# Outer butterfly sums and con sums on GpSimd, and a different order ahead of batch 0

## The chip, the core and the metric

One core of a Trainium2 chip runs the whole program in one launch. The metric is the device time in microseconds (us). In the rows PE is TensorE, DVE is VectorE, ACT is ScalarE, POOL is GpSimd and SP is SyncE, which here only issues transfers.

## The reference

A transformer block on 8 sequences of 512 tokens with 256 features. The feed-forward part has butterfly transforms of ten stages on 1024 hidden features, before and after the gelu.

```
def butterfly(y, weights, dim):                 # weights: (stages, dim/2, 2, 2)
    for stage in range(weights.shape[0]):
        s = 2 ** stage
        a, b = halves of y at distance s        # y reshaped to (nb, 2, s)
        w = weights[stage].reshape(dim // (2 * s), s, 2, 2)
        na  = w[..., 0, 0] * a + w[..., 0, 1] * b
        nb2 = w[..., 1, 0] * a + w[..., 1, 1] * b
        y = stack([na, nb2])
    return y
...
h = xn @ W_exp + b_exp
h = gelu(butterfly(h, up_weights, 1024) + up_bias)      # exact gelu
h = butterfly(h, down_weights, 1024)
y = h @ W_con + b_con + down_bias
...
xn = layernorm(x)
x = x + attention(xn) + ffn(xn)      # 16 heads of 16, rotary embedding, softmax
```

## The kernel before

The butterflies are linear, so they are folded into the weights once, ahead of the batches: the up butterfly into `w_up`, the down butterfly into `w_down`. The seven inner stages (distance below 128) are a matrix for each block of 128 features, built on GpSimd (`inner_up`, `inner_down`) and applied by TensorE. The three outer stages (distance 128, 256, 512) join whole blocks: each is eight sums of a near and a far block, with one weight per partition. That is 24 sums of 128x257 for the up side (`outer_ops(0)`, between `fold_a` and `fold_b`) and 24 of 128x256 for the down side (`outer_ops(1)`, between `con_a` and `con_b`, called con sums here). ScalarE multiplies the far block into a small ring, and VectorE multiplies the near block and adds, in one instruction (L825 for the up side, L817 for con). A folded weight is split into a head and a tail of reduced precision, the tail being the difference.

Attention runs twice over the scores. Layout A (`layout_a`, L1032) gives TensorE scores with queries on partitions, of which VectorE takes row maxima (`maxima`, L695). The maxima are transposed (L946), negated (`shift_parts`, L706 and L708) and sent by SyncE into the stack of q and k rows, so that layout B (`layout_b`, L1044) gives shifted scores with keys on partitions; ScalarE takes their exponentials (L543) and TensorE multiplies them with v (L1053). A batch has 32 steps; each step has one unit of A (two matmuls of 512 columns, in a ring of three banks), one unit of B, on odd steps one product with v, and one dense task from the table `DENSE` in one shared bank: v (L955), up (L966), x transposes (L933) and q/k products (L940) of the next batch, out, con (batch 0 alone, L989: the down side's inner matrix times the con sums), down (L977). Layout A runs `LEAD` = 12 units ahead of B.

Every engine has its own instruction queue, written out by hand in order; semaphores join them. Ahead of batch 0 come the first normalisation, q/k products and rotation, the outer sums, eight units of layout A, the back transposes of the folded up weights into `ps_back` (L1099), their heads on ScalarE (L620) and tails on VectorE (L877), and four more units of A. In batch 0 VectorE does the 24 con sums in steps 2 to 17 (table `CON`), each after a product of ScalarE (L587). The normalisation of the next batch is its statistics in step 1 (L637 to L643), a power on GpSimd (`guess`, L438), and the small products and the scaling in step 3 (L649 to L658); the rotation is in steps 8 to 14, half on VectorE (L672 to L687), half on GpSimd (L428, L432).

Of the kernel before, what the change touches and what calls it, by code (L numbers as in the profile page):

```python
# [37 lines left out]
ALU = mybir.AluOpType  # L38
# [85 lines left out]
def bank_of(task):  # L124

    return BANK.get(task, 0)

# [14 lines left out]
def build(nc, x, w_nat_d, columns, w_path, w_exp_b, w_con_d, tables, rows_d, out):  # L142
    ctx = ExitStack()
    with ctx:
# [51 lines left out]
        con_tmp = sb("con_tmp", [P, 3, EMB])  # L196
# [6 lines left out]
        def cut(start, words):  # L203
# [31 lines left out]
        nat_head, nat_split, up_mixed, up_evac, outer_mul, outer_sum = map(  # L235
            sem, ("nat_head", "nat_split", "up_mixed", "up_evac", "outer_mul", "outer_sum"))
        con_mul, con_sum, con_head, con_folded = map(sem, ("con_mul", "con_sum", "con_head", "con_folded"))
# [50 lines left out]
        def outer_ops(t):  # L288
# [3 lines left out]
            made, i = [0] * HC, 0  # L292
            for n in range(OUTER):
                s = OUTER - 1 - n if t else n
                old, new, far = bufs[n % 2], bufs[(n + 1) % 2], 2 ** s
                before, made = made, [0] * HC
                for q in range(4):
                    a = q // far * 2 * far + q % far
                    z = a + far
                    for half in range(2):  # L300
# [4 lines left out]
                               before[a], before[z])  # L305
                        i += 1
                        made[dst] = i

        def con_ops(s):

            return [op for op in outer_ops(1) if sum(CON[:s]) <= op[0] < sum(CON[:s + 1])]

# [78 lines left out]
        def _(pool):  # L391
# [19 lines left out]
            def inner_down():  # L411

                pool.wait_ge(path_in[1], 32)
                pool.wait_ge(max_done, 2 * SUMS_DONE)
                for n in range(1, INNER):
                    if n > 1:
# [4 lines left out]
                                            ALU.mult).then_inc(path_down, 1)  # L421

# [40 lines left out]
            def batch(b, first, last):  # L463
                for what in POOL_ORDER:
                    if what == "norm3" and not first:
                        normalise(GROUPS * b - 1, 3)
                    elif what == "guess" and not last:
# [12 lines left out]
            inner_up()  # L480
            inner_down()
            pool.wait_ge(col_in, 16)
# [12 lines left out]
        def _(act):  # L495
# [118 lines left out]
            for i, _, far, _, (_, weight), _, made in outer_ops(0):  # L614
                need(act, outer_sum, max(made, i - 2))
# [554 lines left out]
```

## Time and profile before

| | |
|---|---|
| median of 3 runs | 773.5 us (771.91 to 775.87) |
| the profiled execution | 781.43 us, span 779.5 us |
| mean granted TensorE clock | 0.95 |
| busy of the span: PE, DVE, ACT, POOL | 89%, 72%, 59%, 21% |

Times in the rows below are from the span's start. A granted clock of 1.00 is 2.4 GHz, 0.50 is 1.2 GHz. A row of the timeline merges instructions of one kind that follow each other; an idle time in brackets is that of the engine before them, with what ended it. A row of busy times by stretch has the stretch, its length, the busy time (and count of instructions) of PE, its weight loads, DVE, ACT and POOL, the mean granted clock, the busy share of the DMA engines and their GB/s. A row of a group by line has the busy time and the mean ns of one, then the engine's idle time before such instructions.

### The profile page before, as it was taken

How to read it: one execution, taken by the hardware profiler on the slowest of the kernel's cores; microseconds unless marked ns; L12 is line 12 of the kernel's file. 1: busy time of each engine (PE TensorE's matmuls, PEld its weight loads, DVE VectorE, ACT ScalarE, POOL GpSimd, SP SyncE). 2: the span in 40 equal slices, each digit the busy share in tenths (PEclk: the TensorE clock that was granted, in tenths of full speed). 3: DMA queues.
4: the chain of work that ended last, by engine and by line, in shares of the span. 5: the costliest groups of instructions: out<-in, count | busy, mean ns of one | idle time of the engine just before them, and what ended most of it. 6: DMA issues, size and time to landing. Idle time of an engine off the chain costs nothing.

```text
span 779.5 us, 13348 instructions
## 1 busy us (share of the span) xinstructions
PE 696.5 (89%) x4240; PEld 416.5 (53%) x4240; DVE 564.1 (72%) x1044; ACT 457.3 (59%) x818; POOL 166.6 (21%) x115
## 2 busy tenths in 40 slices
PE   3379988989999999989999999999999999999986
PEld 2235444655556555655556555564555555654564
DVE  3889796678876888678866988677856988667522
ACT  2624666735765567736774567636764567646760
POOL 4030141111521032201511042202411051200130
PEclk9757887999999999999999999999999999999998
DMA  8330002410043002410152003410251004210100
GB/s 337 135 126 1 2 7 76 150 42 2 22 156 92 33 1 108 149 41 1 60 155 79 6 1 110 147 41 1 95 161 43 2 2 140 93 41 3 52 5 27
DMA packets 31332, 53.47 MB, mean 69 GB/s; under 512 B 2997, under 2 KB 16821, under 8 KB 30021
## 3 DMA queue, kind: packets, MB, share of 16 engines
q1 hardware_dynamic: 18864, 39.90, 15.0%
q10 hardware_dynamic: 12436, 13.17, 5.0%
q8 instruction: 17, 0.28, 0.2%
q14 instruction: 15, 0.11, 0.0%
HBM read 14.72 MB, written 4.19 MB: 24 GB/s over the span
## 4 chain that ended last, share of the span: by engine, by line
PE 56%; DVE 16%; ACT 9%; issue 9%; DMA 5%; SPq 3%; DVEq 1%; POOL 0%; ACTq 0%; POOLq 0%
PE banks L977 12%; PE banks L966 10%; PE banks L1053 10%; PE banks L1032 7%; PE banks L940 7%; DVE row_max L695 6%; PE banks L1044 5%; DMA stack<-shift 4%; ACT arena L543 2%; PE banks L955 2%; SPq L353 2%; ACT L550 1%; ACT arena L550 1%; ACT qk_raw L532 1%; ACT L543 1%
## 5 line engine op out<-in xcount | busy, mean ns | idle before, releaser
L543 ACT ACTIVATE arena<-banks 128x512 f32<-128x512 f32 x512 | 275.9, 598 | 164.9 <-PE banks L1044 163.2
L695 DVE TENSOR_REDUCE row_max<-banks 128x1 f32<-128x512 f32 x512 | 324.1, 677 | 46.4 <-PE banks L1032 45.1
L1032 PE MATMUL banks<-stack 48*128 48x512 f32 x512 | 157.5, 514 | 27.8 <-DVE row_max L695 16.2
L1053 PE MATMUL banks<-arena 128*32 128x512 f32 x1024 | 139.2, 616 | 0.0
L1044 PE MATMUL banks<-stack 50*128 50x512 f32 x512 | 128.2, 421 | 6.8 <-DMA stack<-shift 3.5
L1032 PEld LDWEIGHTS banks<-stack 48*128 48x128 f32 x512 | 62.9, 191 | 110.9 <-DVE row_max L695 51.5
L966 PEld LDWEIGHTS banks<-xT_now,w_up 128*128 128x128 f32 x768 | 97.3, 192 | 42.0 <-DVE shift L708 10.7
L966 PE MATMUL banks<-xT_now,w_up 128*128 128x256 f32 x768 | 110.5, 294 | 5.5 <-DVE shift L708 2.6
L977 PEld LDWEIGHTS banks<-w_down,g_parts 128*128 128x128 f32 x768 | 96.3, 196 | 28.3 <-issue 24.5
L977 PE MATMUL banks<-w_down,g_parts 128*128 128x256 f32 x768 | 102.6, 291 | 8.5 <-DVE g_parts L776 7.6
L517 ACT ACTIVATE arena<-banks,gelu_bias 128x256 f32<-128x256 f32 x128 | 53.7, 471 | 63.4 <-PE banks L966 63.4
L740 DVE TENSOR_TENSOR arena<-banks,arena 128x256 f32<-128x256 f32 x32 | 13.6, 425 | 94.9 <-PE banks L977 94.9
L1044 PEld LDWEIGHTS banks<-stack 50*128 50x128 f32 x512 | 58.8, 190 | 19.2 <-ACT arena L543 11.5
L451 POOL TENSOR_TENSOR arena<-arena,o_inv 128x256 f32<-128x256 f32 x32 | 20.1, 629 | 206.9 <-DVE o_inv L760 206.9
L428 POOL TENSOR_TENSOR qk_parts<-qk_raw,cos_sin 128x1024 f32<-128x1024 f32 x14 | 33.6, 2397 | 132.7 <-DVE qk_parts L672 132.7
L940 PE MATMUL banks<-xT,w_qkv 128*128 128x512 f32 x192 | 54.9, 426 | 4.9 <-ACT arena L517 1.8
L940 PEld LDWEIGHTS banks<-xT,w_qkv 128*128 128x128 f32 x192 | 35.8, 198 | 30.0 <-ACT qk_raw L532 9.2
L443 POOL TENSOR_TENSOR g_parts<-arena,g_parts 128x1024 fp32r<-128x1024 f32 x16 | 38.9, 2433 | 60.2 <-DVE g_parts L771 60.2
L1053 PEld LDWEIGHTS banks<-arena 128*32 128x32 f32 x1024 | 20.3, 108 | 44.3 <-issue 33.9
L432 POOL TENSOR_TENSOR qk_parts<-qk_parts 128x1024 f32<-128x1024 f32 x14 | 33.2, 2372 | 44.2 <-DVE qk_parts L687 44.2
L459 POOL TENSOR_TENSOR arena<-arena,per_col 128x1024 f32<-128x1024 f32 x8 | 19.0, 2373 | 105.2 <-DMA arena<-x_d 105.2
L532 ACT ACTIVATE qk_raw<-banks,per_row 128x512 f32<-128x512 f32 x28 | 19.3, 689 | 33.0 <-PE banks L940 33.0
(85 smaller groups left out, 562.1 us busy)
## 6 DMA issues: line engine op xcount, KB each, us to landing
stack<-qk_parts SPq DMA_DIRECT2D x128, 192.0 KB
xT_now<-xT SPq DMA_DIRECT2D x8, 1024.0 KB, 7.4
arena<-x_d ACTq DMA_DIRECT2D x8, 512.0 KB, 3.6
out_d<-arena ACTq DMA_DIRECT2D x16, 256.0 KB, 3.2
x_in<-x_d ACTq DMA_DIRECT2D x7, 512.0 KB, 7.1
stack<-shift SPq DMA_DIRECT2D x128, 4.0 KB
fold_b<-w_exp_b_d SPq DMA_DIRECT2D x1, 1028.0 KB, 12.1
con_a<-w_con_d ACTq DMA_DIRECT2D x1, 1024.0 KB, 4.8
```

Of the source, the lines that this page charges most:

```text
L428: nc.gpsimd.tensor_tensor(qk_slot(t, TAIL), qk_raw[:, :, :], sin_b[:, None, :].broadcast_to([P, 2, SEQ]), ALU.mult).then_inc(rope_pool, 1)
L432: nc.gpsimd.tensor_tensor(qk_slot(t, TAIL), qk_slot(t, AGAIN), qk_slot(t, HEAD), ALU.subtract).then_inc(rope_pool, 1)
L443: nc.gpsimd.tensor_tensor(g_parts[:, 1, :HC // 2, :], g_raw[:, :HC // 2, :], g_parts[:, 0, :HC // 2, :].bitcast(F32), ALU.subtract).then_i ...
L517: nc.scalar.activation(g_raw[:, k, :], ps_d[:, j * 2 * P:(j + 1) * 2 * P], ACT.Identity, bias=gelu_bias[:, k:k + 1]).then_inc(raw_up, 1)
L543: nc.scalar.activation(probs[:, kb % 2, 2 * pair + parity, :], ring_b[:, u % RING_B, :], ACT.Exp, scale=SCALE).then_inc(exp_done, 1)
L695: nc.vector.reduce_max(row_max[:, g % 2, parity, pair, qb:qb + 1], ring_a[:, u % RING_A, :], AX.X).then_inc(max_done, 1)
L940: mm = nc.tensor.matmul(ps_d[:, :], w_qkv[:, w, c, i * P:(i + 1) * P], xT[:, a, c, :], start=(c, w, a) == (0, 0, 0), stop=(c, w, a) == (EC ...
L966: mm = nc.tensor.matmul(ps_d[:, j * 2 * P:(j + 1) * 2 * P], w_up[:, w, c, k * P:(k + 1) * P], xT_now[:, a, c, tok], start=(c, w, a) == (0, ...
L977: mm = nc.tensor.matmul(ps_d[:, 0:EMB], g_parts[:, a, k, tok], w_down[:, w, k, :], start=(k, w, a) == (0, 0, 0), stop=(k, w, a) == (HC - 1 ...
L1032: nc.tensor.matmul(ring_a[:, u % RING_A, :], stack[r:r + PROD, g, 0, slot, qb * P:(qb + 1) * P], stack[r:r + PROD, g, 1, slot, :], start=T ...
L1044: nc.tensor.matmul(ring_b[:, u % RING_B, :], stack[r:r + STACK, g, 1, slot, kb * P:(kb + 1) * P], stack[r:r + STACK, g, 0, slot, :], start ...
L1053: mm = nc.tensor.matmul(ps_o[32 * i:32 * i + 2 * HD, :], v_ones[:, kb, head_of(g, i), :], probs[:, kb % 2, i, :], start=kb == 0, stop=kb = ...
```

## The change

- Up side: VectorE keeps the first 14 outer sums. For the last ten, ScalarE multiplies both blocks, the near one into the destination, and GpSimd adds the far one to it.
- Con side: all 24 sums move to GpSimd. For the first 12 (`CON_EARLY`) ScalarE multiplies both blocks ahead of batch 0; for the last 12 GpSimd multiplies the near block itself, and ScalarE multiplies the far ones in steps 0 to 5, ahead of the step's exponentials. The ring of far products has seven places instead of three, behind `fold_b`.
- Layout A is nine units ahead when batch 0 begins, and does two units a step in steps 0 to 2.
- The x of batch 1 is loaded, and its statistics taken, ahead of batch 0; its guess stands between con sums on GpSimd. The first batch's normalisation comes ahead of the weight split on VectorE.
- TensorE's back transposes follow the ninth unit of layout A instead of the eighth, and no longer precede the first transposed maximum.

```diff
-CON = (0, 0, 1, 0, 1, 2, 1, 2, 1, 2, 1, 1, 2, 2, 2, 2, 2, 2)
+CON = (2, 2, 2, 2, 2, 2)
 AHEAD = 14
-SUMS_DONE = (2 * 4 * OUTER - AHEAD + 1) // 2 + 1
+CATCH_UP, EARLY = 4, 1
+CON_EARLY, CON_BEFORE, CON_RING = 12, 14, 7
...
+def ahead(s, first):
+
+    def end(s):
+        return min(SLOT + EARLY + CATCH_UP * (s + 1) // 2, LEAD + s + 1) if first else LEAD + s + 1
+
+    return range(end(s - 1), end(s))
...
+        def summed(engine, count):
+
+            if count > AHEAD:
+                engine.wait_ge(outer_late, count - AHEAD)
+            elif count > 0:
+                engine.wait_ge(outer_sum, count)
...
             def inner_down():
                 pool.wait_ge(path_in[1], 32)
-                pool.wait_ge(max_done, 2 * SUMS_DONE)
...
+            def outer_sums(ops):
+
+                pool.wait_ge(outer_sum, AHEAD)
+                for i, _, _, new, _, _, _ in ops:
+                    pool.wait_ge(outer_near, i + 1 - AHEAD)
+                    pool.wait_ge(outer_mul, i + 1)
+                    nc.gpsimd.tensor_tensor(new, new, outer_slot(i)[:, 0:EMB + 1], ALU.add).then_inc(outer_late, 1)
+
+            def con_sums(ops):
+
+                for i, near, _, new, (weight, _), made, _ in ops:
+                    if i >= CON_EARLY:
+                        need(pool, con_sum, made)
+                        nc.gpsimd.tensor_scalar(new, near, weight, None, ALU.mult).then_inc(con_near, 1)
+                    pool.wait_ge(con_near, i + 1)
+                    pool.wait_ge(con_mul, i + 1)
+                    nc.gpsimd.tensor_tensor(new, new, con_tmp[:, i % CON_RING, :], ALU.add).then_inc(con_sum, 1)
...
             guess(0)
             inner_up()
+            outer_sums(list(outer_ops(0))[AHEAD:])
+            con_sums(list(outer_ops(1))[:CON_EARLY])
             inner_down()
+            con_sums(list(outer_ops(1))[CON_EARLY:CON_BEFORE])
+            guess(1)
+            con_sums(list(outer_ops(1))[CON_BEFORE:])
...
                 for s in range(STEPS):
-                    if s == 0 and first:
-                        load_x(1)
...
-                    exps(b, s)
                     if first:
                         con_products(con_ops(s))
+                    exps(b, s)
...
-                for i, _, far, _, (_, weight), _, made in ops:
+                for i, near, far, new, (near_weight, weight), made, free in ops:
                     if i == 0:
                         act.wait_ge(con_in, 16)
-                    need(act, con_sum, max(made, i - 2))
-                    nc.scalar.activation(con_tmp[:, i % 3, :], far, ACT.Copy, scale=weight).then_inc(con_mul, 1)
+                    need(act, con_sum, max(made, free, i + 1 - CON_RING))
+                    nc.scalar.activation(con_tmp[:, i % CON_RING, :], far, ACT.Copy, scale=weight).then_inc(con_mul, 1)
+                    if i < CON_EARLY:
+                        nc.scalar.activation(new, near, ACT.Copy, scale=near_weight).then_inc(con_near, 1)
...
-            for i, _, far, _, (_, weight), _, made in outer_ops(0):
-                need(act, outer_sum, max(made, i - 2))
+            for i, near, far, new, (near_weight, weight), made, free in outer_ops(0):
+                summed(act, max(made, i - 2, free if i >= AHEAD else 0))
                 nc.scalar.activation(outer_slot(i), far, ACT.Copy, scale=weight).then_inc(outer_mul, 1)
+                if i >= AHEAD:
+                    nc.scalar.activation(new, near, ACT.Copy, scale=near_weight).then_inc(outer_near, 1)
+
+            con_products(list(outer_ops(1))[:2])
+            summed(act, OUTER_OPS)
+            act.dma_start(x_in[:, :, :], x[1].rearrange("(t p) e -> p t e", p=P)).then_inc(x_in_sem, 16)
+            con_products(list(outer_ops(1))[2:CON_EARLY])
             act.wait_ge(up_back, 1)
...
             norm_stats(0, lambda: None)
+            norm_apply(0)
             split_nat(w_qkv[:, :, :, 0:2 * EMB], w_nat[:, :, 0:2 * EMB], 1)
-            norm_apply(0)
...
-            outer_sums(ops[:AHEAD])
+            outer_sums(list(outer_ops(0))[:AHEAD])
             split_nat(w_qkv[:, :, :, 2 * EMB:], w_nat[:, :, 2 * EMB:3 * EMB], 2)
             for unit in range(SLOT):
                 maxima(0, unit)
-                outer_sums(ops[AHEAD + 2 * unit:AHEAD + 2 * unit + 2])
             shift_parts(FRONT_DENSE, 0, ps_dense[0])
-            dve.wait_ge(outer_sum, OUTER_OPS)
+            for unit in range(SLOT, SLOT + EARLY):
+                maxima(0, unit)
+            norm_stats(1, lambda: None)
+            summed(dve, OUTER_OPS)
...
-            for unit in range(SLOT, LEAD):
-                maxima(0, unit)
             batch(0, True, False)
...
-            pe.wait_ge(outer_sum, OUTER_OPS)
+            transpose_max(0, 0, ps_dense[0])
+            for unit in range(SLOT, SLOT + EARLY):
+                layout_a(0, unit)
+            summed(pe, OUTER_OPS)
...
-            transpose_max(0, 0, ps_dense[0])
-            for unit in range(SLOT, LEAD):
-                layout_a(0, unit)
             pe.wait_ge(folded, 2)
```

VectorE from the weight split of v to the start of batch 0, before. `row_max` rows are maxima, the rows that write `fold_b` and `arena` are outer sums, `w_up` is the tail of the folded weight.

```order
L831 TENSOR_TENSOR w_qkv<-w_nat,w_qkv 128x2x256
L695 TENSOR_REDUCE row_max<-banks 128x1 x2
L825 SCALAR_TENSOR_TENSOR arena<-fold_b,per_row,x_in 128x257 x2
...
L825 SCALAR_TENSOR_TENSOR fold_b<-arena,per_row,x_in 128x257 x2
L695 TENSOR_REDUCE row_max<-banks 128x1 x6
L706 TENSOR_SCALAR shift<-banks 16x128
L708 SCALAR_TENSOR_TENSOR shift<-banks,shift 16x128
L874 TENSOR_TENSOR gelu_bias<-fold_b,per_row 128x8
L877 TENSOR_TENSOR w_up<-banks,w_up 128x1024 x2
L695 TENSOR_REDUCE row_max<-banks 128x1 x10
```

The same place now:

```order
L868 TENSOR_TENSOR w_qkv<-w_nat,w_qkv 128x2x256
L740 TENSOR_REDUCE row_max<-banks 128x1 x16
L753 TENSOR_SCALAR shift<-banks 16x128
L755 SCALAR_TENSOR_TENSOR shift<-banks,shift 16x128
L740 TENSOR_REDUCE row_max<-banks 128x1 x2
L682 BN_STATS stats<-x_in 128x6 x4
L686 BN_AGGR mean_var<-stats 128x2 x4
L688 TENSOR_SCALAR ln_tmp<-mean_var 128x4
L912 TENSOR_TENSOR gelu_bias<-fold_b,per_row 128x8
L915 TENSOR_TENSOR w_up<-banks,w_up 128x1024 x2
```

The ten sums between the maxima are gone, the statistics of batch 1 stand ahead of the tails, and the maxima behind the tails belong to batch 0's own steps.

GpSimd from the up side's inner products (`path_up`) to the first rotation (`qk_parts`), before, with `ln_tmp` the guess of batch 1:

```order
L408 TENSOR_TENSOR path_up<-path_up 128x1024
L420 TENSOR_TENSOR arena<-arena 128x32
...
L420 TENSOR_TENSOR mix_down<-mix_down,arena 128x1024
L483 TENSOR_TENSOR per_col<-per_col 128x256
L485 TENSOR_TENSOR per_col<-per_col 128x256
L438 TENSOR_TENSOR ln_tmp<-ln_tmp 128x4
L428 TENSOR_TENSOR qk_parts<-qk_raw,cos_sin 128x2x512
```

The same place now (the pair of L452 and L455 stands ten times behind the guess):

```order
L425 TENSOR_TENSOR path_up<-path_up 128x1024
L445 TENSOR_TENSOR arena<-arena,x_in 128x257 x2
L445 TENSOR_TENSOR fold_b<-fold_b,x_in 128x257 x8
L455 TENSOR_TENSOR con_b<-con_b,fold_b 128x256 x8
L455 TENSOR_TENSOR con_a<-con_a,fold_b 128x256 x4
L436 TENSOR_TENSOR arena<-arena 128x32
...
L472 TENSOR_TENSOR ln_tmp<-ln_tmp 128x4
L452 TENSOR_SCALAR con_a<-con_b,per_row 128x256
L455 TENSOR_TENSOR con_a<-con_a,fold_b 128x256
...
L522 TENSOR_TENSOR per_col<-per_col 128x256
L462 TENSOR_TENSOR qk_parts<-qk_raw,cos_sin 128x2x512
```

Twenty-two adds now stand ahead of the down side's inner products, and two pairs ahead of batch 1's guess. The other ten pairs stand between that guess and the rotation.

## Rows read from the trace of the kernel before

**Rows 1.** Busy times by stretch, first v product to the next batch's: batches 0, 1.

```profile
64.70:172.03 107.33, 95.83 (x525) 55.60 (x524) 80.49 (x149) 66.17 (x124) 19.62 (x11) 0.86 0.15 50
172.03:258.28 86.25, 81.30 (x528) 48.48 (x524) 66.08 (x124) 53.35 (x94) 20.09 (x12) 1.00 0.21 69
```

**Rows 2.** The same view: second v to con or out (batches 0, 1), con to up 5.

```profile
68.70:114.40 45.70, 40.10 (x205) 21.68 (x203) 39.62 (x72) 29.71 (x62) 9.67 (x5) 0.84 0.01 1
174.90:208.80 33.90, 32.31 (x202) 18.00 (x202) 29.30 (x55) 20.97 (x42) 9.47 (x7) 1.00 0.01 2
114.40:134.90 20.50, 16.45 (x68) 8.45 (x64) 12.76 (x23) 14.45 (x25) 3.57 (x3) 0.75 0.21 78
```

**Rows 3.** The same view: two stretches of batch 0.

```profile
80.00:87.00 7.00, 6.85 (x22) 3.24 (x23) 4.46 (x9) 2.78 (x6) 0.00 (x0) 0.51 0.01 2
121.00:131.00 10.00, 9.74 (x35) 5.34 (x35) 6.63 (x13) 6.12 (x14) 2.26 (x2) 0.50 0.19 69
```

**Rows 4.** Groups by line in batch 0 (64.7 to 172): VectorE's con sums.

```profile
L817 DVE SCALAR_TENSOR_TENSOR con_b<-con_a,per_row,con_tmp 128x256 f32<-128x256 f32 x16 | 7.6, 505 | 3.2 <-ACT con_tmp L587 3.1
L817 DVE SCALAR_TENSOR_TENSOR con_a<-con_b,per_row,con_tmp 128x256 f32<-128x256 f32 x8 | 7.1, 920 | 0.0
```

**Rows 5.** Timeline of batch 0: start, us, engine, line, what.

```profile
91.63 2.41 POOL L428 TENSOR_TENSOR qk_parts<-qk_raw,cos_sin 128x1024 f32<-128x1024 f32 x1 [23.30 <-DVE qk_parts L672]
92.60 2.11 DVE L817 SCALAR_TENSOR_TENSOR con_a<-con_b,per_row,con_tmp 128x256 f32<-128x256 f32 x2
...
108.69 2.93 PE L966 MATMUL banks<-xT_now,w_up 128*128 128x256 f32 x12 [2.35 <-DVE shift L708]
```

**Rows 6.** Timeline from the first guess to batch 0's first v product.

```profile
6.47 1.03 POOL L438 TENSOR_TENSOR ln_tmp<-ln_tmp 128x4 f32<-128x4 f32 x1 [3.37 <-DVE ln_tmp L643]
...
9.33 0.15 DVE L649 TENSOR_TENSOR ln_tmp<-ln_tmp 128x4 f32<-128x4 f32 x1
...
33.54 3.30 ACT L616 ACTIVATE x_in<-fold_b,per_row 128x257 f32<-128x257 f32 x8
...
38.39 1.29 DVE L695 TENSOR_REDUCE row_max<-banks 128x1 f32<-128x512 f32 x2 [1.15 <-PE banks L1032]
...
48.34 3.67 DVE L695 TENSOR_REDUCE row_max<-banks 128x1 f32<-128x512 f32 x6
...
51.00 3.67 PE L1099 MATMUL banks<-ident,fold_b 128*128 128x128 f32 x16
...
54.71 1.02 ACT L620 ACTIVATE w_up<-banks 128x1024 fp32r<-128x1024 f32 x1 [8.12 <-PE banks L1099]
54.72 0.39 ACTq L560 DMA_DIRECT2D x_in<-x_d  x1
...
55.77 2.36 DVE L877 TENSOR_TENSOR w_up<-banks,w_up 128x1024 fp32r<-128x1024 f32 x2
...
58.77 1.99 PE L1032 MATMUL banks<-stack 48*128 48x512 f32 x3 [2.74 <-DVE row_max L695]
...
64.70 2.93 PE L955 MATMUL banks<-w_qkv,xT_now 128*128 128x256 f32 x12
```

**Rows 7.** Timeline of GpSimd: inner products of the down side, bias sums.

```profile
49.77 3.12 POOL L420 TENSOR_TENSOR arena<-arena 128x32 f32<-128x32 f32 x5 [33.20 <-DVE row_max L695]
...
55.06 0.73 POOL L483 TENSOR_TENSOR per_col<-per_col 128x256 f32<-128x256 f32 x1
55.86 0.73 POOL L485 TENSOR_TENSOR per_col<-per_col 128x256 f32<-128x256 f32 x1
```

**Rows 8.** DMA issues of the whole program: KB each, median us to landing.

```profile
x_in<-x_d ACTq DMA_DIRECT2D x7, 512.0 KB, 7.1
```

**Rows 9.** Timeline of VectorE in batch 1: normalisation and rotation of the next batch.

```profile
178.63 0.16 DVE L649 TENSOR_TENSOR ln_tmp<-ln_tmp 128x4 f32<-128x4 f32 x1
...
192.36 1.23 DVE L672 TENSOR_TENSOR qk_parts<-qk_raw,cos_sin 128x1024 f32<-128x1024 f32 x1 [1.85 <-ACT qk_raw L532]
```

**Rows 10.** Timeline of ScalarE in batch 0, ahead of the second `w_down` head.

```profile
121.75 0.91 ACT L587 ACTIVATE con_tmp<-con_a,per_row 128x256 f32<-128x256 f32 x2
```

More of the change, by code:

```diff
@@ L291, in outer_ops @@
             bufs, width = ((con_a, con_b), EMB) if t else ((fold_a, fold_b), EMB + 1)
-            made, i = [0] * HC, 0
+            made, read, i = [0] * HC, [0] * HC, 0
             for n in range(OUTER):
@@ L295, in outer_ops @@
                 old, new, far = bufs[n % 2], bufs[(n + 1) % 2], 2 ** s
-                before, made = made, [0] * HC
+                before, made, free, read = made, [0] * HC, read, [0] * HC
                 for q in range(4):
@@ L304, in outer_ops @@
                         yield (i, old[:, a, 0:width], old[:, z, 0:width], new[:, dst, 0:width], weight,
-                               before[a], before[z])
+                               max(before[a], before[z]), free[dst])
                         i += 1
-                        made[dst] = i
+                        made[dst] = read[a] = read[z] = i
         def con_ops(s):
-            return [op for op in outer_ops(1) if sum(CON[:s]) <= op[0] < sum(CON[:s + 1])]
+            first = CON_EARLY + sum(CON[:s])
+            return list(outer_ops(1))[first:first + (CON[s] if s < len(CON) else 0)]
+        def summed(engine, count):
[3 more added lines that the diff above has]
+                engine.wait_ge(outer_sum, count)
         def outer_slot(i):
@@ L466, in batch @@
                         normalise(GROUPS * b - 1, 3)
-                    elif what == "guess" and not last:
+                    elif what == "guess" and not last and not first:
                         guess(b + 1)
@@ L696, in maxima, with maxima_ahead @@
                                          AX.X).then_inc(max_done, 1)
-            def maxima_ahead(b, s):
-                maxima(b + (s + LEAD) // STEPS, (s + LEAD) % STEPS)
+            def maxima_ahead(b, s, first, last):
+                for n in ahead(s, first):
+                    if n < STEPS or not last:
+                        maxima(b + n // STEPS, n % STEPS)
             def shift_parts(count, group, ps_d):
@@ L810, in batch @@
                             gelu_tails(b, tp)
-            def con_sums(ops):
-                for i, near, _, new, (weight, _), made, _ in ops:
-                    need(dve, con_sum, made)
-                    dve.wait_ge(con_mul, i + 1)
-                    nc.vector.scalar_tensor_tensor(out=new, in0=near, scalar=weight, in1=con_tmp[:, i % 3, :],
-                                                   op0=ALU.mult, op1=ALU.add).then_inc(con_sum, 1)
             def outer_sums(ops):
@@ L1061, in batch @@
                             layout_b(b, s)
-                        elif what == "A" and s + LEAD < STEPS:
-                            layout_a(b, s + LEAD)
-                        elif what == "A" and not last:
-                            layout_a(b + 1, s + LEAD - STEPS)
+                        elif what == "A":
+                            for n in ahead(s, first):
+                                if n < STEPS or not last:
+                                    layout_a(b + n // STEPS, n % STEPS)
                         elif what == "V" and s == 1 and not first:
```

19 lines of the change are left out of this document (8 added, 11 removed).

## The prediction

> **What bounds the kernel now.** I read the busy time of each engine from one batch's first v product to the next one's [rows 1]. Batch 1 takes 86.25 us with TensorE busy for 81.3 of them at full clock: its own queue is the bound there, and the later batches run the same code, which the change does not touch. Batch 0 takes 107.33 us, 21.1 more, at a mean granted clock of 0.86. So there is time to gain only ahead of batch 1.
>
> Cutting batch 0 at equal places [rows 2] shows where: from its second v product to the first con product it needs 45.7 us, while batch 1 needs 33.9 to its first out product at the same step; from there to up 5 it needs 20.5. In the 45.7 us VectorE is busy for 39.6 (29.3 in batch 1), and the clock is 0.84. Seven us from 80 are at half clock, the lower of the two levels (1.2 GHz), and ten more from 121 [rows 3].
>
> The third view is VectorE's lines in batch 0 [rows 4]: the con sums are 7.6 + 7.1 = 14.7 us of it, and the eight that read con_b cost 0.92 us instead of 0.51. The timeline shows why [rows 5]: two sums start at 92.60 and need 2.11 us, beside a GpSimd product that holds from 91.63 to 94.04; they end only after it, where two free ones take some 0.9. TensorE is the one that pays: the up product at 108.69 had waited 2.35 us for VectorE, behind such a pair.
>
> **The change, part by part.**
>
> *Start.* The first batch's normalisation no longer waits for the weight split: GpSimd's guess ends at 6.47 + 1.03 = 7.50, and the products after it started at 9.33 [rows 6]. They can start 1.8 us earlier, and transposes, q/k products, rotation, stack transfers and the first 14 outer sums follow one another from there without another long gap. I take 1.8; between 0 (some early transfer lands too late) and 1.8.
>
> *ScalarE up to batch 0.* Its eight products at 33.54 are numbers 8 to 15 of the outer products, 3.30 / 8 = 0.41 us each [rows 6]. Number 14, the first that GpSimd will add, starts at 33.54 + 6 x 0.41 - 1.8 = 34.2. From there ScalarE has 20 products for sums 14 to 23, 4 for con 0 and 1, the issue of the x load (0.39 [rows 6]), and 20 for con 2 to 11: 44 x 0.41 + 0.4 = 18.4, so 52.6. Then come the w_up heads, and the tails end 55.77 + 2.36 - 54.71 = 3.4 us later [rows 6], at 56.0, where they ended at 58.1.
>
> Two other paths must be done by 52.6. TensorE and VectorE: the first maximum starts at 38.39 - 1.8 = 36.6; 16 at 3.67 / 6 = 0.61 end at 46.4; the transposed maximum and the layouts of one more unit take some 1.5, the 16 back transposes 3.67: 51.6. VectorE's statistics for batch 1: x is issued at 34.2 + 24 x 0.41 = 44.0 and lands 7.1 later if it takes as long as the median of its kind [rows 8], at 51.1; some 2 us of statistics end at 53.1, before the first head is there. Both fit, by 1 us or less, so I keep 1 us of slip in the range.
>
> *GpSimd's pace.* An add of 128x256 took 0.73 us, with 0.08 between dependent ones (the next bias sum starts 0.80 later) [rows 7]; ScalarE's two products per sum take 0.82. So ScalarE sets the pace, at a price p per add of 0.82. No row has an add that waits for two semaphores; below 0.73 I see no reason, and above I bound it by the dearest small operation, the 1.03 us guess [rows 6], plus the gap: 1.1. ScalarE's product 10 needs seven con sums, which are 17 adds after 35.2, and four products follow: the heads start at 36.8 + 17p, which passes 52.6 at p = 0.93. At 1.1 the start slips 2.9.
>
> "GPSIMD Engine Reference" of the Trainium skill, section "Performance versus the Vector engine", puts a two-input add at 1.96 times VectorE's time; an estimate by that from the 0.51 us sum is 0.99 plus the gap, p = 1.07, and the sum below would lose 2.4 of its gain.
>
> *From the tails to the second v product.* Before, nine A layouts and four B layouts lay between 58.77 and 64.70, 5.93 us [rows 6]. Now eight and four do, 5.5 us from 56.1: the first v at 61.6. The step after it has two more A layouts, at VectorE's 0.61 each: the second v starts 1.2 later than it would, so 1.9 us earlier than 68.7. The catching up gives back a third of what the start brings. **-1.9.** Bounds: -4 (clock up sooner) to +1 (p = 1.1).
>
> *To the first con product.* All 24 sums leave VectorE; 18 of them lie in this stretch, 10 x 0.505 + 7.1 = 12.2 us, and the batch norm statistics are gone as well. 39.6 - 12.2 = 27.4 is under batch 1's 29.3 [rows 2, 4], so VectorE has room and TensorE's queue should run as in batch 1: 45.7 - 33.9 = 11.8 less. What takes some back: GpSimd is now busy with adds when VectorE comes to the normalisation of batch 1. Three of its small products and a scalar step may each wait for one add: 0 to 4 x 0.73 = 2.9, I take 1.5, and the x transposes of step 4 wait for them. **-10.3.** Bounds: -11.8 to -3.4 (two dips like the one at 80 [rows 3], 6.85 / 2 = 3.4 us each, come back).
>
> The Trainium skill's "SBUF — State Buffer", section "Who interferes with whom", speaks against this part: a VectorE instruction with two SBUF inputs and a GpSimd instruction that reads SBUF shut each other out for a whole instruction. The sums at 92.60 agree. An estimate by it charges the three products alone, 3 x 0.73 = 2.2 if each meets a whole add, and the saving in this stretch would then be 9.6.
>
> Two waits are new. The guess for batch 1 now stands behind 22 adds, the inner products and two con sums: the last add ends at 53.9; inner products 55.06 - 49.77 = 5.3 [rows 7]; two pairs of product and add. GpSimd's product by a column stands in no row; between nothing and the add's 0.73 I take 0.5, a pair 1.4 with gaps; then 1.03: done at 63.0. VectorE wants it 178.63 - 174.9 = 3.7 after the second v [rows 9], at 70.5. Ten more pairs and the bias sums end at 63.0 + 14 + 1.6 = 78.6; the rotation needs GpSimd after the cosine product, which comes 17.5 after the second v [rows 9], about 86. Slack 7 both times, so nothing is charged. Behind the guess on VectorE would stand the maxima, and behind those TensorE's layouts. ScalarE's con products of steps 0 to 5 wait for con sums at most up to number 17, at about 67; step 4 comes later.
>
> *Con products to up 5.* Here ScalarE loads its gelu table, and TensorE waits for exponentials; that stays, and so, I assume, does the dip at 121. What goes is the pair of con products ahead of the second w_down head, 0.91 [rows 10]. **-0.9**; bounds 0 to -5.8 (with the dip gone, 9.74 / 2 more).
>
> After up 5 nothing differs. Sum: -1.9 - 10.3 - 0.9 = -13.1, so a profiled span of 766.4 for 779.5. The profiled run took 781.43, the median of the runs is 773.5, 7.9 less; I take the difference over to that: **760.4 us**.
>
> **The rivals.** 0.5% (3.9 us) is about what this measurement can tell from no change.
>
> A, as forecast: batch 0 paced by TensorE, 755 to 765. Chance 0.61.
>
> B, the clock: it falls again between the v and con products, because TensorE still has holes (the norm waits above, the x transposes). For: the dip at 80 [rows 3] lies where the x transposes of batch 1 stand in TensorE's queue, and those still wait for VectorE. Against: batch 1 has the same steps at 1.00 [rows 2]. Two dips cost 6.8: 767. Chance 0.22.
>
> C, nothing to measure: the 45.7 us are TensorE's own (40.1 busy) at whatever clock a batch with cold start gets, and only the start's gain stays: 1.9 + 0.9, 770.7. Against it stand the VectorE waits. Chance 0.09.
>
> D, slower: GpSimd's price. Its chain is ready for the rotation at 50.3 + 34p (from 35.2: 34 adds, the inner products' 5.3, 12 products of 0.6 with their gap, the guess and the bias sums), wanted at 85.8 plus the slip of the start, 17(p - 0.93); from p = 1.16 on VectorE stands at the rotation's turn with the maxima behind it. Slip and stall together cost 34p - 35.5: all of the gain is gone at p = 1.43, and 3.9 us more at 1.54, twice the 0.73 row. At 1.6 it would be 779. Chance 0.08.
>
> Range: A with its bounds and B, 753.5 to 769, leaves out C and D. Faster 0.83 (A, B), same 0.09 (C), slower 0.08 (D).
>
> **What the profile after would show.** The first v product near 61.6 and the second near 67; first v to first v of batch 1 near 97 (107.3 less the part of the 13.1 that comes after the first v); no VectorE sum in batch 0, and its busy time from second v to con near 28; GpSimd busy almost without a gap from 35 to 79, an add every 0.82; no wait of VectorE for the guess or of the turn for GpSimd. I am wrong if an add takes over 1.1, if TensorE shows half clock for more than one stretch before the con products, or if the statistics wait for x.

## The result and the profile after

The changed kernel takes 768.97 us (median of 14 runs, 762.34 to 770.96). On the same chip the kernel before takes 775.75 us (14 runs, 769.31 to 781.17): ratio 0.9908, 95% interval 0.9885 to 0.9932, so 6.8 us less. On another chip, 6 runs of it and 17 of the kernel before gave 766.12 against 776.51 us, 0.9881 (0.9841 to 0.9920), 10.4 us less. The forecast was 760.4 us and 13.1 less. It is faster, as forecast, but by 0.9 to 1.2 per cent only, a half to four fifths of the forecast gain. The profiled run took 770.23 us, with a span of 768.1.

Busy time of the engines by stretch in the profile after (columns: stretch, its length, then PE, PEld, DVE, ACT, POOL busy with instruction counts, PE's granted clock, DMA share, GB/s): batch 0 from first v to first v, second v to con, con to up 5.

```profile
62.02:161.94 99.92, 92.23 (x528) 53.88 (x527) 67.07 (x118) 59.51 (x108) 37.37 (x34) 0.89 0.16 54
67.60:104.40 36.80, 35.45 (x204) 19.37 (x203) 28.42 (x51) 23.58 (x48) 21.48 (x22) 0.92 0.01 1
104.40:124.80 20.40, 16.31 (x68) 8.54 (x64) 10.86 (x19) 12.88 (x21) 5.20 (x3) 0.75 0.21 78
```

Against [rows 1, 2]: VectorE's busy time in the second stretch is 28.42 us for 39.62 (forecast: near 28), TensorE fills 35.45 of 36.80 us, and the stretch is 8.9 us shorter. From con to up 5 nothing moved, the clock of 0.75 neither.

Timeline of the start in the profile after, which answers to [rows 6]:

```profile
7.57 0.16 DVE L694 TENSOR_TENSOR ln_tmp<-ln_tmp 128x4 f32<-128x4 f32 x1 [1.22 <-POOL ln_tmp L472]
...
37.38 9.65 DVE L740 TENSOR_REDUCE row_max<-banks 128x1 f32<-128x512 f32 x16 [1.14 <-PE banks L1068]
...
43.86 0.39 ACTq L661 DMA_DIRECT2D x_in<-x_d  x1
...
52.32 1.41 DVE L682 BATCH_NORM_STATS2 stats<-x_in 128x6 f32<-128x256 f32 x4 [2.79 <-DMA x_in<-x_d]
52.51 1.91 ACT L665 ACTIVATE w_up<-banks 128x1024 fp32r<-128x1024 f32 x2
...
54.52 2.34 DVE L915 TENSOR_TENSOR w_up<-banks,w_up 128x1024 fp32r<-128x1024 f32 x2
```

The guess's products start at 7.57 and ScalarE's w_up heads at 52.51 (forecast 52.6). But the statistics of batch 1 waited 2.79 us for x, issued at 43.86 and not there before 52.3: 8.4 us, where 7.1 was assumed [rows 8]. The tails behind them end at 56.86 for a forecast 56.0.

GpSimd's timeline in the profile after, the end of its new work:

```profile
58.67 0.93 POOL L452 TENSOR_SCALAR con_a<-con_b,per_row 128x256 f32<-128x256 f32 x1
59.69 0.73 POOL L455 TENSOR_TENSOR con_a<-con_a,fold_b 128x256 f32<-128x256 f32 x1
...
62.08 1.05 POOL L472 TENSOR_TENSOR ln_tmp<-ln_tmp 128x4 f32<-128x4 f32 x1
...
76.44 0.73 POOL L455 TENSOR_TENSOR con_b<-con_b,fold_b 128x256 f32<-128x256 f32 x1 [2.09 <-ACT fold_b L624]
...
83.10 0.73 POOL L524 TENSOR_TENSOR per_col<-per_col 128x256 f32<-128x256 f32 x1
89.10 2.42 POOL L462 TENSOR_TENSOR qk_parts<-qk_raw,cos_sin 128x1024 f32<-128x1024 f32 x1 [5.27 <-DVE qk_parts L717]
```

The add takes 0.73 us, as the bias sums did [rows 7]. The product by a column takes 0.93, above both the 0.5 taken and its bound of 0.73. The chain ends at 83.83 instead of 78.6. Not all of that is the product: 2.09 us are a wait for a product of ScalarE (the row at 76.44), which two further profiles do not have; there the chain ends at 80.74 and 80.94. GpSimd then still stands idle for 5.27 us (4.96 and 4.95 in the other two): there was slack, and it shrank.

VectorE's normalisation of batch 1 in the profile after:

```profile
72.87 0.60 DVE L698 TENSOR_SCALAR ln_tmp<-ln_tmp 128x4 f32<-128x4 f32 x1
73.50 0.41 DVE L700 TENSOR_TENSOR ln_tmp<-ln_tmp 128x4 f32<-128x4 f32 x1
73.95 1.51 DVE L703 TENSOR_SCALAR x_in<-x_in,mean_var,ln_tmp 128x256 f32<-128x256 f32 x4
```

In the first batch, with GpSimd idle, the same lines took 0.17, 0.16 and 1.38 us, so sharing cost 0.81 us here; in two further profiles L703 took 2.46 and 2.47, and the sum of the extra is 1.3. The forecast had 1.5.

### The profile page after: what moved, and what is told of

Read it like the earlier page. It is cut to its first block, busy times and chain, and to the rows that moved or that the text cites. A ratio compares the mean times of both kernels' runs of the same rounds, so it can differ in the third digit from the quotient of the medians.

```text
span 768.1 us, 13388 instructions
## 1 busy us (share of the span) xinstructions
PE 691.0 (90%) x4240; PEld 412.8 (54%) x4240; DVE 547.0 (71%) x1010; ACT 465.2 (61%) x840; POOL 201.7 (26%) x161
## 4 chain that ended last, share of the span: by engine, by line
PE 56%; DVE 14%; ACT 11%; issue 9%; DMA 5%; SPq 2%; POOL 1%; DVEq 1%; ACTq 0%; POOLq 0%
PE banks L1013 12%; PE banks L1002 11%; PE banks L1089 10%; PE banks L976 7%; PE banks L1068 7%; DVE row_max L740 5%; PE banks L1080 5%; DMA stack<-shift 4%; PE banks L991 3%; ACT arena L582 2%; SPq L370 2%; DMA x_in<-x_d 2%; DVE stats L682 1%; ACT L589 1%; ACT arena L589 1%
## 5 line engine op out<-in xcount | busy, mean ns | idle before, releaser
L1068 PE MATMUL banks<-stack 48*128 48x512 f32 x512 | 154.8, 513 | 26.6 <-DMA stack<-qk_parts 11.6
L1013 PEld LDWEIGHTS banks<-w_down,g_parts 128*128 128x128 f32 x768 | 94.3, 192 | 28.8 <-issue 24.9
L1013 PE MATMUL banks<-w_down,g_parts 128*128 128x256 f32 x768 | 100.6, 287 | 8.4 <-DVE g_parts L823 7.6
L556 ACT ACTIVATE arena<-banks,gelu_bias 128x256 f32<-128x256 f32 x128 | 53.7, 471 | 64.7 <-PE banks L1002 64.7
L1080 PEld LDWEIGHTS banks<-stack 50*128 50x128 f32 x512 | 58.6, 189 | 18.4 <-ACT arena L582 11.6
L1089 PEld LDWEIGHTS banks<-arena 128*32 128x32 f32 x1024 | 20.3, 108 | 43.9 <-issue 33.2
## 6 DMA issues: line engine op xcount, KB each, us to landing
fold_b<-w_exp_b_d SPq DMA_DIRECT2D x1, 1028.0 KB, 12.5
```

The source lines that it names most:

```text
L556: nc.scalar.activation(g_raw[:, k, :], ps_d[:, j * 2 * P:(j + 1) * 2 * P], ACT.Identity, bias=gelu_bias[:, k:k + 1]).then_inc(raw_up, 1)
L1013: mm = nc.tensor.matmul(ps_d[:, 0:EMB], g_parts[:, a, k, tok], w_down[:, w, k, :], start=(k, w, a) == (0, 0, 0), stop=(k, w, a) == (HC - 1 ...
L1068: nc.tensor.matmul(ring_a[:, u % RING_A, :], stack[r:r + PROD, g, 0, slot, qb * P:(qb + 1) * P], stack[r:r + PROD, g, 1, slot, :], start=T ...
L1080: nc.tensor.matmul(ring_b[:, u % RING_B, :], stack[r:r + STACK, g, 1, slot, kb * P:(kb + 1) * P], stack[r:r + STACK, g, 0, slot, :], start ...
L1089: mm = nc.tensor.matmul(ps_o[32 * i:32 * i + 2 * HD, :], v_ones[:, kb, head_of(g, i), :], probs[:, kb % 2, i, :], start=kb == 0, stop=kb = ...
```

## The experiments

**1. Both kernels profiled again.** No edit.

> The kernel before, unchanged, profiled once more. Theory 1 (one profiled execution of before stood for all, and it was a slow one): its batch 0, first v product to the next batch's, comes out below 105 us at a mean clock above 0.87, the span nearer 772 than 779.5. Theory 2 (batch 0 costs 107 us each time, and the gain is lost again after batch 0): 106.5 to 108 us, as in the first profile.

> As before_1, a third profile of the same program. Theory 1: batch 0 scatters by some 5 us from profile to profile, and the scatter goes with the stretches at half clock. Theory 2: within 1 us of 107.3.

> As before_1, a fourth profile. Theory 1: the mean batch 0 of the four profiles is some 102 to 104 us. Theory 2: 107.

> The changed kernel, profiled once more. Theory 1: batch 0 scatters too, around 98 to 100 us, so that the mean difference to before is some 4 to 6 us and not the 7.4 of the first pair of profiles (107.3 against 99.9). Theory 2: 99.9 within 1 us.

The runs took 777.83, 769.18 and 773.25 us (before) and 761.70 (after). Busy times by stretch, second v to con and con to up 5, in the first, second and third repeat of before:

```profile
68.81:114.51 45.70, 40.10 (x205) 21.68 (x203) 39.60 (x71) 29.64 (x62) 9.67 (x5) 0.84 0.01 1
114.51:135.06 20.55, 16.44 (x69) 8.47 (x65) 12.82 (x23) 14.51 (x25) 3.58 (x3) 0.75 0.21 77
```
```profile
68.98:110.20 41.22, 35.62 (x202) 19.59 (x203) 39.18 (x71) 28.95 (x60) 8.70 (x5) 0.96 0.01 1
110.20:129.13 18.93, 14.81 (x68) 7.20 (x65) 13.34 (x24) 15.09 (x27) 4.54 (x3) 0.82 0.23 84
```
```profile
69.21:110.43 41.22, 35.58 (x204) 19.47 (x202) 39.16 (x71) 29.16 (x61) 8.70 (x5) 0.96 0.01 1
```

and in the repeat of after:

```profile
65.51:101.01 35.50, 33.49 (x204) 18.11 (x203) 29.41 (x52) 23.76 (x48) 22.38 (x23) 0.95 0.01 1
101.01:119.42 18.41, 13.74 (x69) 6.80 (x65) 10.89 (x19) 12.79 (x21) 5.21 (x3) 0.91 0.23 86
```

The same program needs 45.7 or 41.2 us for this stretch, at a granted clock of 0.84 or 0.96: in the second repeat PE has full clock from 69 to 105 (1.00), and the half-clock stretch of [rows 3] at 80 is not there. The profile the forecast was made from, 781.43 us, showed the long form. The scatter of theory 1 is there, with other numbers: batch 0 took 107.41, 100.96 and 102.41 us in the repeats of before, so the first came out as theory 2 says, and the mean of the four profiles is 104.5 for the 102 to 104 expected; in the repeat of after it took 96.08, below the 98 to 100 expected. Starts read from the timelines of all seven profiles (us):

| | first v | second v | con | up 5 | next v | span |
|---|---|---|---|---|---|---|
| before | 64.70 | 68.71 | 114.39 | 134.95 | 172.03 | 779.5 |
| first repeat | 64.80 | 68.81 | 114.51 | 135.06 | 172.21 | 776.0 |
| second repeat | 65.27 | 68.98 | 110.20 | 129.13 | 166.23 | 767.4 |
| third repeat | 65.50 | 69.21 | 110.43 | 130.74 | 167.91 | 771.1 |
| after | 62.02 | 67.59 | 104.39 | 124.82 | 161.94 | 768.1 |
| repeat | 60.41 | 65.51 | 101.01 | 119.42 | 156.49 | 759.6 |
| second repeat | 60.58 | 65.66 | 101.24 | 119.65 | 156.88 | 763.1 |

**2. The kernel after once more, beside the next three.**

> The kernel after again, on the same chip as the three others, so that they have their own comparison. Theory 1 (a profiled execution of a kernel is one draw among several patterns of TensorE's clock): batch 0 between 96 and 100 us, span between 759 and 769 us, and 6 to 8 us below the kernel before. Rival (the gain of 13 us that the sum gave comes whenever the pattern is the same): 12 to 14 us below the kernel before on this chip.

766.12 us against 776.51, 10.4 less; batch 0 took 96.3 us. That lies between the 6 to 8 of theory 1 and the 12 to 14 of the rival: neither number was met, and the change is worth more here than in the first comparison.

**3. The con sums back on VectorE**, all 24 of them (the expectation says 18). ScalarE's products go back with them, into the steps, behind the exponentials and into a ring of three; all else is as in the kernel after.

```diff
-CON = (2, 2, 2, 2, 2, 2)
+CON = (0, 0, 1, 0, 1, 2, 1, 2, 1, 2, 1, 1, 2, 2, 2, 2, 2, 2)
-CON_EARLY, CON_BEFORE, CON_RING = 12, 14, 7
+CON_EARLY, CON_BEFORE, CON_RING = 0, 0, 3
...
+                    nc.vector.scalar_tensor_tensor(out=new, in0=near, scalar=weight, in1=con_tmp[:, i % CON_RING, :],
+                                                   op0=ALU.mult, op1=ALU.add).then_inc(con_sum, 1)
```

> All 18 con sums of batch 0 go back to VectorE, one fused sum each, with ScalarE's products in a ring of three as in the kernel before; GpSimd's outer sums, the shorter start and the catch-up of layout A stay. Theory 1 (the con sums on VectorE and ScalarE made the steps between the second v and con long; moving them is most of the gain): second v to con back to 41 to 46 us where the kernel after takes 35.5 to 36.8, second v still at 65.5 to 67.6, batch 0 (first v to first v) about 103 us, and the time 4 to 6 us above the kernel after. Rival (the catch-up of layout A, two units a step, is what made the steps shorter): second v to con stays within 2 us of the kernel after's, and the time within 0.3 per cent of it.

780.53 us: slower than before (ratio 1.0060, 1.0026 to 1.0094) and 14.4 above the kernel after on the same chip. Its busy times from second v to con and VectorE's con sums in batch 0 (line, count, busy and mean ns, idle ahead):

```profile
66.75:110.48 43.73, 38.09 (x204) 20.76 (x203) 38.94 (x70) 28.95 (x61) 8.74 (x5) 0.90 0.01 1
```
```profile
L847 DVE SCALAR_TENSOR_TENSOR con_b<-con_a,per_row,con_tmp 128x256 f32<-128x256 f32 x16 | 8.1, 536 | 2.7 <-ACT con_tmp L611 2.6
L847 DVE SCALAR_TENSOR_TENSOR con_a<-con_b,per_row,con_tmp 128x256 f32<-128x256 f32 x8 | 7.2, 924 | 0.0
```

VectorE is back at 38.94 us, and the first con product starts at 110.48, where the faster profiles of before have it, though the first v came 4 us earlier. The wait that the forecast named, TensorE for VectorE ahead of the last up product before con [rows 5], is gone in the kernel after (first line) and back here (second):

```profile
101.12 1.68 PE L1002 MATMUL banks<-xT_now,w_up 128*128 128x256 f32 x12
```
```profile
105.73 2.40 PE L995 MATMUL banks<-xT_now,w_up 128*128 128x256 f32 x12 [2.37 <-DVE shift L738]
```

The stretch of theory 1, 41 to 46 us, came. Its batch 0 of about 103 and its 4 to 6 us did not: batch 0 took 109.98 us, and the time is 14.4 above. Behind up 5 alone 3.1 us were lost (40.31 us to the next v, against 37.23 in the kernel after beside it), where TensorE waited 1.82 us for a transfer, and its clock then fell to 0.50 for some 4 us. Without the con move the earlier start and the catch-up bring nothing that lasts; why undoing it costs more than the whole gain of 10.4 us stays open.

**4. The catch-up taken out.** Units 9 to 11 go back to the front.

```diff
-        return min(SLOT + EARLY + CATCH_UP * (s + 1) // 2, LEAD + s + 1) if first else LEAD + s + 1
+        return LEAD + s + 1
...
+            for unit in range(SLOT + EARLY, LEAD):
+                layout_a(0, unit)
             pe.wait_ge(folded, 2)
```

> The kernel after without the catch-up: units 9 to 11 of layout A are made and reduced in the front, as in the kernel before (PE issues them behind the back transposes, VectorE's maxima stand behind the up weights' tails), and the steps of batch 0 then take one unit each. All con sums stay on GpSimd. Theory 1 (the con move is the gain and needs no catch-up; six maxima of 0.6 us only change place): first v about 3 us later, at 63 to 65 us, second v to con shorter by 1 to 2 us than the kernel after's 35.5 to 36.8, and the time within 2 us of the kernel after. Rival (the earlier start that the catch-up allows is a gain of its own): the first v is 3 us later, second v to con stays at 35 to 37, and the time is 3 us or more above the kernel after.

764.11 us, against 776.27 for before (ratio 0.9866, 0.9821 to 0.9911). The first v came at 60.87, not later than in the kernel after, since PE now fills its ring while it waits for the weights; the second at 64.77. Busy times, second v to con:

```profile
64.77:99.61 34.84, 32.27 (x205) 17.80 (x203) 29.39 (x52) 23.97 (x48) 23.31 (x25) 1.00 0.01 1
```

At full clock throughout, the stretch takes 34.84 us, 0.9 more than batch 1's 33.90 [rows 2]. The kernel after did not run on this chip, so the times are compared by their ratios to before: 0.9866 here, 0.9908 and 0.9881 for the kernel after. Theory 1 holds in that, though the 3 us of delay it expected did not come: the catch-up brings nothing that can be measured.

**5. A longer GpSimd chain.** Its last ten con multiplies are issued twice; the added product is not used.

```diff
+                        if i >= CON_BEFORE:
+                            nc.gpsimd.tensor_scalar(o_rows[:, 0, 0:EMB], near, weight, None, ALU.mult)
```

> GpSimd's last 10 con multiplies of batch 0 are issued twice, the extra one into an unused tile: an added computation whose product is not used. Each took 0.93 us, so GpSimd's chain to the bias sums grows by about 9 us. In the kernel after that chain ended at 83.8 us and the next thing on GpSimd waited 5.3 us. Theory 1 (GpSimd's chain has 5 us of slack and no more): the chain ends near 93, the rotation and what waits for it comes about 4 us late, con and the time are later by 2 to 4 us. Rival (GpSimd's chain is off the path by more than it shows, as PE's products are limited by other work): con starts within 1 us of the kernel after's and the time is within 0.3 per cent of it.

769.99 us, 3.9 above the kernel after on this chip. GpSimd's timeline in this run:

```profile
90.65 0.74 POOL L526 TENSOR_TENSOR per_col<-per_col 128x256 f32<-128x256 f32 x1
91.35 2.42 POOL L464 TENSOR_TENSOR qk_parts<-qk_raw,cos_sin 128x1024 f32<-128x1024 f32 x1
```

The chain ends at 91.39, the rotation's product follows without the idle time that stood there before, 5.5 us later than in the kernel after beside it (85.90), and second v to con takes 37.81 us for 35.58. The chain ends 10.45 us later than in the kernel after beside it (80.94); 4.95 us of that were slack there, and the rest is the delay of 5.5 us: that part of theory 1 holds. What the delay costs is less sure. The two intervals overlap (0.9880 to 0.9946, 0.9841 to 0.9920), the first v was 0.8 us later already, ahead of the first added product at 62.94, and at the same clock of 0.92 the first profile after took 36.80 us; so the price in the stretch is 1.0 to 2.2 us, read from one profile. This is the place of rival D.

**6. The down weights' heads on VectorE**, so that ScalarE goes straight to gelu:

```diff
-                    nc.scalar.activation(w_down[:, 0, 2 * i:2 * i + 2, :], ps_d[:, :].rearrange("p (k e) -> p k e", k=2),
-                                         ACT.Copy).then_inc(con_head, 1)
...
+                    nc.vector.tensor_copy(w_down[:, 0, 2 * i:2 * i + 2, :],
+                                          ps_d[:, :].rearrange("p (k e) -> p k e", k=2)).then_inc(con_head, 1)
```

> Only the copies of the folded down weights' first rows out of PSUM (four, in the con steps) move from ScalarE to VectorE. In the kernel after, ScalarE's first of them waits for the first con product and gelu with its table load stands behind it, while PE then idles 2.4 us and runs at half clock for 10 us. Theory 1 (gelu's chain sets this stretch): ScalarE reaches gelu about 2 us earlier, the idle of PE behind the second con product goes, con to up 5 falls from 18.4 to 20.4 us to 15 to 17, and the time is 2 to 5 us below the kernel after. Rival (the stretch is paced by the con products and by VectorE, which now has four more copies): con to up 5 unchanged within 1 us or longer, and the time within 0.3 per cent of the kernel after.

762.73 us (759.53 to 766.25), ratio 0.9829 (0.9792 to 0.9866): 3.4 below the kernel after beside it, the fastest version that was timed without additions; the two intervals overlap. Timeline around gelu in the kernel after, then in this one:

```profile
105.56 0.60 ACT L546 ACTIVATE w_down<-banks 128x512 fp32r<-128x512 f32 x1 [0.91 <-PE banks L1025]
...
106.17 1.28 ACT L589 ACT_TABLE_LOAD   x1
...
107.47 2.00 ACT L589 ACTIVATE arena<-arena 128x1024 f32<-128x1024 f32 x2
...
110.85 0.79 PE L1068 MATMUL banks<-stack 48*128 48x512 f32 x1 [2.36 <-DVE row_max L740]
```
```profile
102.78 1.28 ACT L585 ACT_TABLE_LOAD   x1
...
104.08 2.01 ACT L585 ACTIVATE arena<-arena 128x1024 f32<-128x1024 f32 x2
...
107.47 0.49 PE L1067 MATMUL banks<-stack 48*128 48x512 f32 x1 [0.76 <-DVE row_max L736]
```

and its busy times from con to up 5:

```profile
102.51:118.05 15.54, 12.15 (x69) 6.27 (x65) 13.56 (x23) 10.62 (x17) 5.22 (x3) 1.00 0.28 102
```

The table load starts 0.3 us behind the first con product's start instead of 1.8, TensorE's idle time falls from 2.36 to 0.76 us, and in this profile the half clock is gone: 15.54 us at 1.00 for 18.41 to 20.40. In the profile of the same edit with the added matmuls of experiment 7 the idle time is 0.76 us again, but the clock fell to 0.50 from about 109 to 115.5:

```profile
101.82:119.69 17.87, 15.00 (x68) 8.26 (x64) 13.54 (x23) 10.70 (x17) 5.20 (x3) 0.81 0.24 89
```

So the shorter chain to gelu and the shorter idle time are shown twice, and at a like clock (0.82) the stretch took 18.93 us in the second repeat of before. That the dip goes with them was seen in one profile of two; the dip that the forecast took for granted can be absent, but this edit alone does not secure it.

**7. TensorE kept busy in the front** of both kernels and of the last one, by matmuls whose products nothing reads:

```diff
+            for _ in range(28):
+                nc.tensor.transpose(ps_dense[0][:, 0:P], ident[:, :], ident[:, :])
...
+            warm(34)
             pe.wait_ge(ones_in, 32)
```

> The kernel before with matmuls added to PE whose products nothing reads: 28 small ones ahead of the first transposes, 34 ahead of the wait for the stack, two behind each layout A of the front, 10 in the wait for the up weights. They lie in PE's idle time and keep it busy. In before's four profiles PE stands at half clock from 29 or 31 us to 68 or 70, and second v to con takes 45.7 or 41.2 us by the pattern. Theory 1 (what differs between profiles of one kernel is the clock that PE's idle front leaves behind): the half-clock stretches of the front go, second v to con is 41 us or less, and the time is 3 to 8 us below the kernel before. Rival (the clock does not follow PE's work, or the steps are paced by VectorE): the same stretches stay, second v to con 41 to 46, and the time within 0.3 per cent.

> The kernel after with the same added matmuls (one behind each layout A of the front, 14 behind the back transposes). With the clock of the front the same in both, the difference to the kernel before with them is what the change is worth by itself. Theory 1 (the profiled run of before was a slow draw, and the change is worth less than the sum): the difference is 7 to 10 us, second v to con 35 to 36 us against 41. Rival (the change is worth the sum's 13 us, and the kernel after loses part of it to its own half-clock front): the difference is 12 to 14 us, and the time falls 4 us or more further below the kernel after than the same matmuls bring before.

> The added matmuls together with the down weights' heads on VectorE (the version of 762.7 us). Theory 1 (the two gains lie in different stretches): 3 to 6 us below 762.7, so 756 to 760 us, batch 0 about 94 us and no half-clock stretch behind the first v. Rival (the heads on VectorE gained only because the clock stood higher in those runs): the gain of the heads is gone, and the time is within 1 us of the kernel after with the same matmuls.

775.51 (before: 775.98), 763.16 and 761.82 us. Busy times in the kernel before with them:

```profile
20.80:37.80 17.00, 14.13 (x63) 11.47 (x61) 15.60 (x26) 12.56 (x29) 0.00 (x0) 1.00 0.32 113
37.80:54.90 17.10, 16.09 (x37) 7.76 (x38) 14.45 (x28) 3.88 (x9) 3.53 (x6) 0.50 0.37 139
```

and, for comparison, the front of the kernel before:

```profile
29.00:69.00 40.00, 25.32 (x66) 14.57 (x67) 35.37 (x71) 14.41 (x31) 7.38 (x9) 0.50 0.26 93
```

The half clock of the front was cut, but did not go. With the matmuls the clock stands at 1.00 until 37.8 and falls to 0.50 within 3.88 us of idle time ahead of the stack; it stays there to 54.9, with TensorE busy for 16.09 of 17.10 us, is at 1.00 again to 65.1, and at 0.50 once more to 71.5. From 29 to 69 its mean is 0.74 for 0.50. The time did not follow: 775.51 against 775.98 us, and second v to con took 43.55 us. Those are the rival's time and stretch, though its "same stretches stay" is only half true. (The half clock from 29 or 31 to 68 or 70 that the expectation names is unbroken in two of the four profiles of before; in the second repeat 54.6 to 58.0 stood at 0.99.) The pair differs by 12.4 us, which speaks for the rival's 12 to 14; but batch 0 differs by 7.7 of them only (103.7 for 96.0), as in theory 1, and 6.6 come ahead of the first v (66.34 for 59.73), where the two kernels got different additions and the kernel before's first v came later than in any of its profiles without them (64.70 to 65.50). On what the change is worth the pair settles nothing. The heads on VectorE are 1.3 us better here, between both expectations, and the two intervals overlap; batch 0 took 95.5 us there for about 94, and the half clock behind the first v that theory 1 saw gone stayed (experiment 6).

## Why the size of the prediction was wrong

The step that failed is the term **second v to con, -10.3**, together with the last sentence of the sum, "I take the difference over". Its target was right: 45.7 - 10.3 = 35.4 us was forecast, and 36.80, 35.50, 35.58 and, at full clock without the catch-up, 34.84 were measured. Its base was not: 45.7 us at a clock of 0.84 is one of two forms of the same program. The other form took 41.22 us at 0.96, so 4.5 us of the 10.3 were clock that this one execution had lost. At like clock, 41.22 us (0.96) against 35.50 and 35.58 (0.95), the change is worth 5.7 us in this stretch. Over the profiles in the table (four of before, three of after) the terms are:

| term | forecast | before, mean | after, mean | measured |
|---|---|---|---|---|
| start to second v | -1.9 | 68.9 | 66.3 | -2.7 |
| second v to con | -10.3 | 43.5 | 36.0 | -7.5 |
| con to up 5 | -0.9 | 20.1 | 19.1 | -1.0 |
| up 5 to next v | 0 | 37.1 | 37.1 | 0.0 |
| behind it | 0 | 603.9 | 605.2 | +1.3 |
| span | -13.1 | 773.5 | 763.6 | -9.9 |

The forecast span, 766.4 us, lies among the spans after (759.6 to 768.1); only before's 779.5 stood at the top of its own (767.4 to 779.5). With the 1.9 us by which the profiled time of before exceeds its span, 766.4 would have been a time of 768.3, and 768.97 was measured. Taking 13.1 off a median that lay 7.9 us lower counted the lost clock of one execution as a gain of the change. That 768.3 comes so close is luck in part: in the first pair of profiles the five terms came to -1.1, -8.9, -0.1, 0.0 and, behind batch 0, -1.3, in all -11.4. That 773.5 was the median of three runs and 775.75 that of fourteen adds 2.3 to the miss in absolute time. The +1.3 behind batch 0 is within what that code differs by from profile to profile (601.2 to 607.5). And the table's 9.9 is more than the 6.8 of the 14 runs, because two of its three profiles after, 759.6 and 763.1 us, are faster than most of those (spans of 760.2 to 768.8).

Of the other steps: the earlier **start** held (1.76 us at the first products; 1.0 to 2.2 at the first maximum, 37.38, 36.24 and 36.38 for 38.39; the first v at 60.4 to 62.0 for 61.6). The **heads** came at 52.51 for 52.6, but the **statistics waited for x**, a sign that was named as one of being wrong; it cost about 0.9 us, and the early start covered it, as the tails ended at 56.86 for 58.13 before. **GpSimd's pace** was right (0.80 us per sum, 0.82 forecast); the 1.96 times that "GPSIMD Engine Reference" of the Trainium skill, section "Performance versus the Vector engine", measured for an add of 2048 columns does not agree, as the 0.73 us of this add of 256 is 1.43 times the 0.51 of VectorE's sum (product and add in one). The **product by a column** was mis-sized, 0.93 for 0.5, and the slack of 7 us was 5.3; since it was not used up, this cost nothing. The **price at the normalisation** was 0.8 to 1.3 us for 1.5: "SBUF — State Buffer" of the Trainium skill, section "Who interferes with whom", agrees in kind, and the estimate of 2.2 worked out by it was too high. The batch norm statistics, which the forecast counted as gone from second v to con, stood ahead of it before (64.0 to 67.2 us), and 19 con sums of 12.5 us lay in it for the 18 of 12.2; neither moves the term. The **con to up 5** term came out at its -0.9 by luck, as at like clock nothing moved: at 0.75 the stretch took 20.3 to 20.6 us before and 20.4 after, and at 0.82 it took 18.93 before (second repeat), 18.93 without the catch-up and 18.94 in experiment 5. The table's -1.0 is the clock, 0.91 in two of the profiles after. That its dip must stay was not borne out (experiment 6).

Rival A named the mechanism, as TensorE is busy for 33.5 to 35.5 us of the stretch, but the time lies 4.0 us above its 755 to 765 and 2.0 above rival B's 767. B's lost clock came back in part: in the two repeats of after the clock is at 0.50 from about 74.3 to 77.5, after TensorE had waited 1.5 us for VectorE's scaling ahead of the x transposes, as B named it. The 0.92 to 0.95 of the stretch, next to the 34.84 us at 1.00 without the catch-up, is worth 0.7 to 2.0 us, an estimate.

What stays open: the change is worth 6.8 us in one comparison and 10.4 in another, and no run here shows what makes one execution's clock take the longer form. GpSimd's part of the outer sums and the earlier start were not undone by themselves.

## What to carry to other kernels

Before pricing a change against a stretch of one profiled execution, look at its granted clock and compare that execution's time with the other runs: if it is their slowest, its lost clock is no gain of the change. Work the target out from a stretch that already runs as the changed one would (batch 1 and a price for sharing here, within 1.4 us), take the base from several executions, and compare stretches at like clock. Moving work to an idle engine paid here because the engine that gave it up was what TensorE waited for; undoing two of the parts, each by itself, showed that the con sums carried the gain and the catch-up none of it.

## What the runs showed of the hardware

- GpSimd's product of 128x256 by a per-partition column took 0.93 us, more than its two-input add of that size (0.73).
- The same program's batch 0 took 101.0 to 107.4 us in four executions of the kernel before, the shorter ones at a higher granted clock; the whole span went from 767.4 to 779.5.
- In the kernel before with added matmuls TensorE's clock fell within an idle time of 3.88 us and stayed at half for 17.1 us, with the engine busy for 16.09 of them. The mean clock of the front rose from 0.50 to 0.74 and the time did not change.
- With the heads on ScalarE, the stretch from con to up 5 went with the clock and not with the change: 20.3 to 20.6 us at 0.75, 18.9 at 0.82, 18.4 at 0.91.
- A load of 512 KB took 8.4 us to land while the DMA engines were busy for 0.63 of that time; the median of its kind was 7.4 in that run and 7.1 before.
